# Low parts of the query, key and value weights on GpSimd in place of VectorE

### Which function is being tuned?

```python
xn = _layernorm(x)                              # x: 1250 x 768
qkv = xn @ W_qkv.T                              # 12 heads of 64
q, k = elu(q) + 1.0, elu(k) + 1.0
kv = einsum('bhnd,bhne->bhde', k, v)
out = einsum('bhnd,bhde->bhne', q, kv) / (einsum('bhnd,bhd->bhn', q, k.sum(-2)) + 1e-6)
out = out @ W_proj.T + b_proj
```

### What was edited?

GpSimd makes both low parts for the five later pairs, at the start of its program for this stage and in the order of the pairs. It waits for the same signals of ScalarE and sends the same signals as VectorE did. VectorE's two calls per pair are gone.

```diff
@@ GpSimd's program
             nc.gpsimd.memset(vf[:, :, 128:130], 1.0).then_inc(ones_col, 1)
+
+            def low_part(i, part, high, low):
+                pool.wait_ge(high, i)
+                nc.gpsimd.tensor_tensor(w_low[:, :, part], w_raw[:, :, part], w_high[:, :, part].bitcast(F32),
+                                        ALU.subtract).then_inc(low, 1)
+
+            for i in range(1, PAIRS):
+                low_part(i, slice(128, 384), kv_high, kv_low)
+                low_part(i, slice(0, 128), q_high, q_low)
             pool.wait_ge(bp_in, 16)
@@ VectorE's program
-
-            def low_part(i, part, high, low):
-                dve.wait_ge(high, i)
-                nc.vector.tensor_tensor(w_low[:, :, part], w_raw[:, :, part], w_high[:, :, part].bitcast(F32),
-                                        ALU.subtract).then_inc(low, 1)
@@
                 for c in range(QC):
                     maxima(2)
                     q_features(i, c)
-                    if c == 0:
-                        low_part(i + 1, slice(128, 384), kv_high, kv_low)
                     if c == 1:
                         state(i)
-                low_part(i + 1, slice(0, 128), q_high, q_low)
                 maxima(2)
```

### What does the profiler show before the change?

One profiled execution on the slowest core, in us unless ns is written; L12 is line 12 of the kernel. 1 busy time (PEld: TensorE's weight loads), 2 busy tenths in 40 slices (PEclk: granted clock), 3 DMA queues, 4 the chain that ended last, 5 costly groups with the idle time before them and its releaser, 6 DMA issues.

```text
span 1353.6 us, 19985 instructions
## 1 busy us (share of the span) xinstructions
PE 1292.9 (96%) x7893; PEld 1221.9 (90%) x7893; DVE 950.2 (70%) x1659; ACT 505.5 (37%) x850; POOL 132.8 (10%) x102
## 2 busy tenths in 40 slices
PE   5899889999998999999999999999999999999886
PEld 5667559999998999999999999999999999999784
DVE  6676758999998536955775576567656765668577
ACT  4335233344345214443324333433342334233473
POOL 5000000000001220121002101200130012000000
PEclk9999989999998999999999999999999999999998
DMA  9210020322215557111011102110201021104003
GB/s 251 84 71 1 1 105 25 116 88 79 88 47 173 172 174 182 39 39 41 1 74 38 42 1 73 39 41 1 74 39 42 0 74 39 43 1 149 0 1 114
DMA packets 24229, 90.12 MB, mean 67 GB/s; under 512 B 3617, under 2 KB 5598, under 8 KB 21067
## 3 DMA queue, kind: packets, MB, share of 16 engines
q1 hardware_dynamic: 23215, 86.57, 19.9%
q10 hardware_dynamic: 924, 2.30, 0.6%
HBM read 77.80 MB, written 11.06 MB: 66 GB/s over the span
## 4 chain that ended last, share of the span: by engine, by line
PE 58%; DVE 4%; ACT 1%; issue 0%; DVEq 0%
PE psum L1866 29%; PE psum L104 9%; PE psum L105 9%; PE psum L106 9%; PE psum L1880 1%; PE psum L1920 1%; DVE acc L1605 0%; DVE hN L1488 0%; DVE acc L1526 0%; DVE acc L1510 0%; PE psum L1935 0%; DVE pick L1580 0%; ACT xn L1739 0%; PE psum L1905 0%; DVE stats L1527 0%
## 5 line engine op out<-in xcount | busy, mean ns | idle before, releaser
L1866 PE MATMUL psum<-hN,prob 125*125 125x193 f32 x2400 | 408.8, 327 | 0.0
L1866 PEld LDWEIGHTS psum<-hN,prob 125*125 125x125 f32 x2400 | 395.4, 187 | 0.2
L1694 ACT ACTIVATE prob<-prob,acol 125x1250 f32<-125x1250 f32 x120 | 160.2, 1335 | 281.3 <-DVE prob L1466 281.3
L1472 DVE SCALAR_TENSOR_TENSOR prob<-prob,cnt 125x1250 f32<-125x1250 f32 x120 | 176.1, 1467 | 125.0 <-ACT prob L1694 125.0
L1466 DVE SCALAR_TENSOR_TENSOR prob<-vrow,ncol,urow 125x1250 f32<-125x1250 f32 x120 | 183.3, 1528 | 9.5 <-PE psum L1866 9.5
L873 DVE CUSTOM_DVE_ANT_0 junk<-mask,arow 125x1250 bf16<-125x1250 uint8 x112 | 163.2, 1457 | 2.9
L1448 POOL TENSOR_TENSOR x1l<-x1T,x1h 128x750 fp32r<-128x750 f32 x50 | 87.9, 1758 | 535.0 <-ACT x1h L1702 535.0
L104 PE MATMUL psum<-woh,xlh 128*125 128x384 f32 x360 | 127.9, 355 | 1.0 <-DVE acc L1510 1.0
L105 PE MATMUL psum<-wol,xlh 128*125 128x384 f32 x360 | 123.0, 342 | 0.0
L106 PE MATMUL psum<-woh,xll 128*125 128x384 f32 x360 | 122.2, 340 | 0.0
L104 PE MATMUL psum<-wph,x1h 128*125 128x384 f32 x330 | 118.2, 358 | 3.9 <-PEq L694 1.9
(11 more groups left out here) (253 smaller groups left out, 2157.0 us busy)
## 6 DMA issues: line engine op xcount, KB each, us to landing
arow<-scratch_a SPq DMA_DIRECT2D x12, 625.0 KB, 3.9
urow<-scratch_uv SPq DMA_DIRECT2D x12, 625.0 KB, 4.0
vrow<-scratch_uv SPq DMA_DIRECT2D x12, 625.0 KB, 7.3
wT<-in_w_turned SPq DMA_DIRECT2D x6, 1152.0 KB, 7.9
wq_raw<-in_w_qkv SPq DMA_DIRECT2D x6, 1152.0 KB, 7.0
wp_raw<-in_w_pair SPq DMA_DIRECT2D x6, 1152.0 KB, 7.2
wo_raw<-in_w_out SPq DMA_DIRECT2D x6, 1152.0 KB, 5.1
xN<-in_x SPq DMA_DIRECT2D x10, 336.0 KB
```

The source lines that it names most:

```text
L1472: nc.vector.scalar_tensor_tensor(prob[n % RING][:, :], prob[n % RING][:, :], 1.0, cnt[:, n % NT, :], op0=ALU.min, op1=ALU.mult).then_inc(p ...
L1694: nc.scalar.activation(prob[n % RING][:, :], prob[n % RING][:, :], ACT.Exp, bias=acol[:, n // NT, n % NT:n % NT + 1]).then_inc(e_ready, 1)
L1866: last = nc.tensor.matmul(bank(t // 2)[0:P, 193 * (t % 2):193 * (t % 2) + 193], ring[:, t * P:(t + 1) * P], hN[i % 2][:, j, 193 * s:193 * ...
```

### How fast was the old version?

| | before |
|---|---|
| median of 3 runs | 1353.52 us (1352.18 to 1357.45) |
| the profiled execution's own time | 1355.47 us |
| its span | 1353.6 us |
| TensorE busy | 1292.9 us (96%) |
| VectorE busy | 950.2 us (70%) |
| ScalarE busy | 505.5 us (37%) |
| GpSimd busy | 132.8 us (10%) |
| 368.60 to 381.80 us, queries of a pair: TensorE, VectorE, GpSimd busy | 13.20, 12.89, 0.00 us |

### What happened to the run time?

New time over old: 1.009, so slower.

The changed kernel takes 1366.13 us (median of 5 runs, 1364.96 to 1367.64) against 1355.1 us for the kernel before on the same chip (median of 5 runs): a ratio of 1.009 with a 95% interval of 1.0074 to 1.0105. It is slower by some 11 us.

What follows compares the result with a forecast made beforehand. TensorE was taken to bound the attention stage, so VectorE's 13.5 us would not come off directly; at most half a microsecond at the stage's end gave about -0.5 us of 1353.5 us: 1353.0 us, range 1349.5 to 1358 us.

Steps and rivals of the forecast that it cites:

- TensorE sets the time of the stage and doesn't wait for VectorE there: Attention stage: TensorE starts the next pair's key matmul at 381.63 us without idle time, beside a fully loaded VectorE.
- The move frees 13.5 us of VectorE and costs time on GpSimd alone: Five pair changes: two subtractions per pair leave VectorE, about 13.5 us, none in TensorE's path; the price falls on GpSimd.
- a less loaded VectorE gives its reciprocals sooner: Pair changes: earlier reciprocals let ScalarE start the high part sooner, widening the margin of 0.8 to 1.9 us.
- GpSimd's wide subtraction takes 4.4 to 5.5 us and still comes in time: Pair change: 1536 elements in 4.4 to 5.5 us, with 6.25 us available before TensorE needs the low part.
- The wait of 4.03 us at the stage's end stays: Stage end: TensorE idles 4.03 us for VectorE's last reciprocals; VectorE can be early by only 0.47 us.
- The rival: Pair changes: GpSimd and VectorE hold each other up, TensorE stands some 2 us at each; near 1366 us, slower chance 0.07.

### Why was the prediction wrong?

The main cause: a VectorE instruction with two inputs in SBUF that comes up while GpSimd's subtraction runs stands still until near its end. In the changed kernel one pair change holds VectorE for 3.15 us under the wide subtraction (keys and values) and 1.48 us under the narrow one (queries), and only 2.70 us of work had left VectorE. VectorE already set the pace of a pair, so the whole difference of 1.9 us reaches the end: a pair takes about 2.1 us longer (the last 0.2 us is not accounted for), 10.5 us over five, and TensorE's last wait of the stage ends 10.05 us later. With the same ten subtractions on GpSimd beside the unchanged VectorE program, on data that no one needs, the kernel took 1379.55 us in place of 1353.77; with memsets of the same busy time in their place it took 1354.48 us.

Point by point:

- *TensorE sets the time of the stage and doesn't wait for VectorE there.* This failed too, though it would have cost the forecast little by itself. From 240 to 420 us the trace of the kernel before has no wait of VectorE on record. A pair took 37.30 us; with the subtractions left out it took 37.08 us, VectorE waited for 10.2 us in that stretch, and the kernel took 1351.83 us. So VectorE set the pace, 0.22 us a pair above TensorE's own: it had no room, and taking 2.70 us from it could win only that 0.22 us. The prediction saw VectorE's full load (12.89 of 13.20 us busy in a query stretch), but took the lack of waits on TensorE's side for room on VectorE's.
- *The move frees 13.5 us of VectorE and costs time on GpSimd alone.* This is the step that failed and that made the loss. The second cost, on VectorE, was left out of the sum: about 23 us (10.6 us on the row maxima and 12.5 us on the first query features). VectorE's busy time went up, from 950.2 to 960.2 us. The sentence that a less loaded VectorE gives its reciprocals sooner fell with it: TensorE waits 11.0 us for what ScalarE scales by them, in place of 5.9.
- *GpSimd's wide subtraction takes 4.4 to 5.5 us and still comes in time.* It took 4.2 us, a little under the estimate (4.65 the first time, inside it), and was ready 1.95 us ahead of TensorE's matmul in the pair change from 342.40 us on; no wait of TensorE for GpSimd is on record in the stage. Being slower than VectorE's 1.75 us cost nothing by itself.
- *The wait of 4.03 us at the stage's end stays.* It did, at 4.04 us.
- *The rival.* It named the two engines holding each other up, and its time, 1366 us, is the one measured. That agreement is luck, as its path was another one: it let the subtraction take 8 us and the weights come late, and neither happened. What came late were VectorE's reciprocals. With a chance of 0.07 for slower the rival was rated too low, and the trace of the kernel before could have raised it. After the five pair changes a VectorE subtraction of the same line and shape took 0.42 us while GpSimd was idle and 2.05 us under GpSimd's addition of 768 elements a partition, one of the ten from which the prediction took a price for GpSimd:

```profile
434.29 2.22 POOL L859 TENSOR_TENSOR xt<-xt,bp 125x768 f32<-125x768 f32 x1 [237.91 <-DMA bp<-in_b_proj]
...
428.84 0.42 DVE L921 TENSOR_TENSOR yl<-y_first,yh 128x250 fp32r<-128x250 f32 x1 [1.25 <-ACT yh L1072]
434.74 2.05 DVE L921 TENSOR_TENSOR yl<-y_first,yh 128x250 fp32r<-128x250 f32 x1
```

VectorE's row maxima and query features take both inputs from SBUF as that subtraction does.

The Trainium skill, page "SBUF — State Buffer", section "Who interferes with whom", states that a VectorE instruction with two SBUF inputs contends with a GpSimd instruction that reads SBUF, not with one that only writes it. The Trainium skill adds in that page's section "Summary: rules for kernel authors" that the second of the two to issue is blocked until the first has finished. The traces agree on each point they can show: the two-input query feature took 3.74 us under GpSimd's subtraction and 0.59 us under its memset; the row maximum that was under way when GpSimd began kept 1.46 us; and a product of an input in PSUM and one in SBUF took 0.29 us while the narrow subtraction ran. GpSimd was held in its turn: its narrow subtraction took 1.84 us where VectorE's instruction under way had 0.09 us left, and 2.59 us where it had 0.89 us left.

What stays open: the memset kernel and the kernel with extra subtractions differ by 25.1 us, 5.0 us a pair, while the holds read from one pair change sum to 4.6 us. Nor was a GpSimd operation tried that reads a single input, so the runs don't part the number of its inputs from the operation.

### What carries over to other kernels?

An elementwise step that is moved from VectorE to GpSimd is not free for VectorE: where both read two operands from SBUF, VectorE pays about GpSimd's whole remaining duration, which for this subtraction was longer than doing the work itself (3.15 us of hold against 1.75 us saved). Before such a move, list which VectorE instructions will run under it and where their inputs lie, and ask how far VectorE can slip before the bottleneck engine waits. VectorE's own waits tell: in the kernel before, VectorE was 98% busy in the query stretch that was read, waited for nobody over 180 us and had no room, though TensorE beside it was busy for 100%. GpSimd work that only writes was free here (1354.48 us against 1353.77).

### What did the runs show of the hardware?

- The hold comes with a GpSimd subtraction, which reads SBUF, and not with memsets, which only write. Memsets of 1536 and 768 elements a partition, three at a time (4.26 and 2.34 us), left VectorE's two-input instructions at 0.59, 1.75 and 1.46 us; a subtraction of the same shapes stretched them to 3.73 and 2.89 us.
- The hold goes both ways in the traces. GpSimd's subtraction of 768 elements a partition took 1.84 and 2.59 us in the changed kernel and 1.95 and 2.05 us in the kernel with extra subtractions, where the two-input VectorE instruction under way had 0.09, 0.89, 0.24 and 0.34 us left: without that rest 1.70 to 1.75 us in these four. The wide one took 4.21 and 4.65 us in the changed kernel, with 0.88 and 1.30 us left: 3.33 and 3.35 us. No run was made to test this. The 2.59 us in the timeline of the changed kernel, GpSimd first, then VectorE:

```profile
234.63 2.59 POOL L859 TENSOR_TENSOR wq_low<-wq_raw,wq_high 128x768 fp32r<-128x768 f32 x1 [9.54 <-ACT wq_high L1010]
...
234.07 1.45 DVE L882 CUSTOM_DVE_ANT_0 junk<-mask,arow 125x1250 bf16<-125x1250 uint8 x1
```

- The hold doesn't need shared data: GpSimd's subtraction on a tensor that VectorE doesn't touch in this stage stretched the same instructions as the one on the weights (3.73 us against 3.74, and 2.89 against 2.94).
- It shows as a longer instruction in the trace, not as idle time: VectorE's busy time grew by 10.0 us although ten instructions had left it, and its waits do not name GpSimd.
